# One of 96 gathered tiles per loop turn copied row by row, by SyncE and ScalarE

## The chip, the cores and the metric

The kernel runs on 1 core of one Trainium2 chip. The metric is the device time of one launch in microseconds (us), as the median of several runs. The core has five engines that run their own instruction streams and meet only at semaphores: TensorE (PE; PEld is its weight load), VectorE (DVE), ScalarE (ACT), GpSimd (POOL) and SyncE (SP). SP has no arithmetic here: it waits, loads registers and issues DMAs. A suffix q (SPq, ACTq) marks an instruction of an engine's sequencer.

## What is computed

A graph layer: rows of x are normalised and clipped at zero, each of 6,250 nodes takes the features of its 32 neighbours one after the other through an LSTM with 128 hidden units, and the last hidden state is projected and added to x.

```python
h = jnp.maximum(_layernorm(x, axis=-1), 0.0)
seq = h[dst].reshape(6250, 32, 128)          # dst is edge_index[1]
def step(carry, x_t):
    h, c = carry
    gates = x_t @ w_ih.T + h @ w_hh.T + b_ih + b_hh
    i, f, g, o = jnp.split(gates, 4, axis=-1)
    c = sigmoid(f) * c + sigmoid(i) * jnp.tanh(g)
    h = sigmoid(o) * jnp.tanh(c)
    return (h, c), None
(h_last, _), _ = jax.lax.scan(step, zeros, swapaxes(seq, 0, 1))
return x + h_last @ w_lin.T + b_lin
```

## The kernel before

The product of every node's feature with w_ih is made once, as a table `gate_table` in HBM with one row of 512 floats (2 KB, the four gates) per node. A step of the LSTM then needs, for each node, the table row of its neighbour of that step. The first step goes another way; the other 31 read the table.

**Tiles, groups, units.** The nodes are 48 tiles of 128 and a tail of 106. Four tiles make a group (12 groups, `BIG`), the tail is a thirteenth. A unit is one group in one step. The loop body `passes` takes two steps, so a pass is 26 units, k from 0 to 25: six full groups, the tail (k = 6), six full groups, and the same again (the second tail is k = 19). There are 16 passes (i from 0 to 15); the first and the last stand outside the hardware loop, 14 turns are in it (L249 to L253).

**Who does what in a unit.** PE brings the four gathered tiles of the group into PSUM with 16 transposes (`rows_in`, L526 to L533), and adds the hidden part with 12 matmuls of 512 columns (`hidden_in`, L535 to L545). Two sets of four PSUM banks alternate between units. ACT does, in this order: the output gate of unit k (L652), tanh of its cell (L662, which waits at L661 for `cell_ready`), the candidate and the forget gate of unit k + 1 (L633, L639), the rounding of h (L666) and the input gate of unit k + 1 (L643). DVE makes the products between (L865, L880, L894, L873, L899).

**Gathers.** POOL issues one indirect DMA per tile (L400): 128 rows of `gate_table` chosen by a column of `step_idx`. It works into a ring of 8 slots of `rows`, each one group. Ahead of a slot it waits until PE has used what was there (`rows_used`, L394). Semaphore `rows_landed` tells PE that a slot is full (L555). A pass has 24 full units, so 96 gathers. At the start of a step POOL also waits for the step's `step_idx` (L379).

**The tail** is copied by SP, one DMA per row. For each step SP runs `load_steps`: it waits until PE has used all rows of the step before last (L334), loads `step_idx` (L338), asks for the byte offsets of the next tail (`load_starts`, L302), and in `copy_tail` reads 16 offsets at a time into registers (L321) and issues one DMA of 2 KB per row (L326), 106 in a step. It waits at L315 for its offsets and at L317 for the tail buffer. At the end SP stores the output (L349, L352).

Of the kernel before, what the change touches and what calls it, by code (L numbers as in the profile page):

```python
# [15 lines left out]
TAIL_IDX_SLOT = 24  # L16
LAST_ASKED = 2
LOADED = 16


FORGET, INPUT, OUTPUT, CAND = range(4)
# [55 lines left out]
def lstm_gnn(nc, x, steps, tail_steps, w_ih_t, w_hh_t, b_ih, b_hh, w_lin_t, b_lin, out):  # L77
# [13 lines left out]
    SLOTS = 8  # L91
    FIRST_SLOT = SLOTS - full_tiles * dim // (TPG * gates)
    TAIL_AT = BIG // 2
    sched = Schedule([*range(TAIL_AT), BIG, *range(TAIL_AT, BIG)], BIG, n_steps)
    assert 2 * BIG % SLOTS == 0
# [5 lines left out]
    tail_starts = nc.dram_tensor("tail_starts", (n_steps, P), I32, kind="Internal").ap()  # L101

    with ExitStack() as ctx:
        def sb(name, shape, dt=F32):
# [53 lines left out]
        tail_idx = sb("tail_idx", [n_steps, P], I32)  # L158
        row_starts = sb("row_starts", [1, 2, P], I32)

        cell = sb("cell", [P, GROUPS + 2, W])
# [3 lines left out]
        first_feat = sb("first_feat", [P, 2, W])  # L165
        tanh_c = sb("tanh_c", [P, 2, W])
        h_tail = sb("h_tail", [P, tail])
        ps = ctx.enter_context(nc.psum_tensor("ps", [P, 8, 512], F32))
# [48 lines left out]
        tail_starts_stored = sem("tail_starts_stored")  # L217
        row_starts_loaded = [sem(f"row_starts_loaded{s}") for s in range(2)]
        tails_cleared = sem("tails_cleared")
        gathers_cleared = sem("gathers_cleared")  # L220
        cand_summed = sem("cand_summed")
        forget_summed = sem("forget_summed")
# [15 lines left out]
        out_ready = sem("out_ready")  # L238
        out_stored = sem("out_stored")

        def width(g):
            return W if g < BIG else tail

# [5 lines left out]
        def passes(eng, body):  # L249
            body(0)  # L250
            with eng.Fori(1, sched.passes - 1) as i:
                body(i)
            body(sched.passes - 1)  # L253

        def raw_unit(i, k):

# [11 lines left out]
        @block.sync  # L268
        def _(sp):

            xv = x[0:full_tiles * P, :].rearrange("(n p) d -> p n d", p=P)
            for c, (t0, t1) in enumerate(x_chunks):
                sp.dma_start(x_sb[:, t0:t1, :], xv[:, t0:t1, :]).then_inc(x_loaded[c], 16)
                if c == 0:

                    sp.dma_start(step_idx[:, 0, :], steps[0:1, :, :].rearrange("a p n -> p (a n)")
                                 ).then_inc(idx_loaded[0], 16)
                    n0, even = full_tiles * P, tail - tail % 16
                    sp.dma_start(x_sb[0:even, full_tiles, :], x[n0:n0 + even, :]).then_inc(x_loaded[len(x_chunks)], 16)
                    sp.dma_start(x_sb[even:tail, full_tiles, :], x[n0 + even:n_nodes, :]  # L280
                                 ).then_inc(x_loaded[len(x_chunks)], 16)
            sp.dma_start(step_idx[:, 1, :], steps[1:2, :, :].rearrange("a p n -> p (a n)")).then_inc(idx_loaded[1], 16)
            sp.dma_start(tail_idx[:, :], tail_steps).then_inc(tail_idx_loaded, 16)
            sp.dma_start(w_hh_sb[:, :], w_hh_t).then_inc(weights_loaded, 16)
            sp.dma_start(w_lin_sb[:, :], w_lin_t).then_inc(weights_loaded, 16)

            def store_tile(t, k, n):
                sp.wait_ge(table_row_ready, t + 1)
                sp.dma_start(table[bass.ds(t * P, n), :], table_rows[0:n, k, :]).then_inc(table_stored[k], 16)

            with sp.Fori(0, full_tiles // 4) as c:
# [15 lines left out]
            table_bytes = table.bitcast(U8).rearrange("(a n) b -> a (n b)", a=1)  # L307

            def copy_tail(i, s):

                t = 2 * i + s
                if not (isinstance(i, int) and t == n_steps - 1):
                    load_starts(t + 1, 1 - s)
                sp.wait_ge(row_starts_loaded[s], 16 * (i + s))
                sp.sem_inc(tails_cleared, 1)  # L315

                wait_from_one(sp, tail_used, t - 1)  # L317
                sp.sem_inc(tails_cleared, 1)
                for r0 in range(0, tail, LOADED):
                    r1 = min(r0 + LOADED, tail)  # L320
                    _, starts = nc.values_load_multi_w_load_instructions(  # L321
                        row_starts[:, s, r0:r1], engines=[mybir.EngineType.SP],
                        min_val=0, max_val=(n_nodes - 1) * ROW,
                        skip_runtime_bounds_check_because="the DMA itself checks the address of the row")
                    for r, start in zip(range(r0, r1), starts):
                        sp.dma_start(tail_rows[r:r + 1, s, :].bitcast(U8), table_bytes[:, bass.ds(start, ROW)]  # L326
                                     ).then_inc(tail_landed[s], 16)

            def load_steps(i):
                for s in range(2):  # L330
                    if isinstance(i, int) and i == 0 and s == 0:
                        continue

                    wait_from_one(sp, rows_used, sched.full(i, sched.width * s) - sched.full_width)  # L334
                    if isinstance(i, int) and 2 * i + s == 2:
                        wait_from_one(sp, tail_used, 1)
                    if not (isinstance(i, int) and i == 0):
                        sp.dma_start(step_idx[:, s, :], steps[bass.ds(2 * i + s, 1), :, :].rearrange("a p n -> p (a n)")  # L338
                                     ).then_inc(idx_loaded[s], 16)
                    copy_tail(i, s)  # L340

            passes(sp, load_steps)

# [12 lines left out]
        def _(pool):  # L356
# [16 lines left out]
            def gather(i):  # L373
                for k in range(sched.body):
# [22 lines left out]
                        pool.wait_ge(first_transposed, BIG // (SLOTS - FIRST_SLOT) * (slot - FIRST_SLOT + 1))  # L397
                    pool.sem_inc(gathers_cleared, 1)
                    for j in range(TPG):
                        pool.indirect_dma_start(  # L400
                            rows[:, slot, j, :], None, table,
                            bass.IndirectOffsetOnAxis(
                                ap=step_idx[:, s, g * TPG + j:g * TPG + j + 1].bitcast(U32), axis=0),
                        ).then_inc(rows_landed[slot], 16)
# [4 lines left out]
        def _(pe):  # L409
# [99 lines left out]
            def gate_sums(i):  # L509
                for k in range(sched.body):  # L510
# [14 lines left out]

                    def rows_in(q):  # L526
                        tiles = ([(tail_rows[0:tail, s, :], tail)] if is_tail
                                 else [(rows[:, slot, j, :], P) for j in range(TPG)])
# [18 lines left out]
                    if is_tail:  # L547
                        if first_step:
                            pe.wait_ge(first_tail_landed, 16)
                        else:  # L550
                            pe.wait_ge(tail_landed[s], 16 * tail * (i + s))
                    else:

                        uses = (2 * BIG // SLOTS) * i + (sched.full(0, k) - BIG) // SLOTS + 1
                        pe.wait_ge(rows_landed[slot], 16 * TPG * uses)  # L555

                    wait_from_one(pe, cand_active, unit - 1)
                    last = rows_in(CAND)
# [32 lines left out]
        def _(act):  # L591
# [72 lines left out]
            def round_h(i, k):  # L664
                act.wait_ge(h_computed, sched.unit(i, k) + 1)
                nc.scalar.activation(h_hi[:, sched.group(k), :], ps[:, 4 * (k % 2) + OUTPUT, :], ACT.Copy  # L666
                                     ).then_inc(h_hi_ready, 1)

            def activations(i):
                if isinstance(i, int) and i == 0:  # L670
                    activate_cand(0, 0)
                    activate_input(0, 0)
                for k in range(sched.body):
                    activate_output(i, k)
                    tanh_cell(i, k)
                    following = sched.following(i, k)
                    if following:
# [313 lines left out]
```

## Time and profile before

| | us |
|---|---|
| Time, median of 3 runs | 1983.31 (1981.4 to 1984.21) |
| The profiled execution, its own time | 1980.9 |
| Its span, first to last instruction | 1979.1 |
| PE busy | 1887.1 (95%) |
| POOL busy | 1455.4 (74%) |
| ACT busy | 1422.4 (72%) |
| DVE busy | 1362.2 (69%) |

The span is the stretch of the profiled execution between its first and last instruction; the execution's own time is 1.8 us longer. Register, branch, semaphore and DMA-issuing instructions are not counted as busy, so SP has no busy time at all in this table, however many DMAs it issues. PE's busy share counts matmul records that overlap their neighbours' pipeline time. "issue" as a releaser means that the engine waited for nothing that the profile shows.

### The profile page before, as it was taken

What the parts mean: (1) busy time and instruction counts of PE and PEld (TensorE: products, weight loads), DVE (VectorE), ACT (ScalarE), POOL (GpSimd) and SP (SyncE); (2) the same over time, 40 slices, a digit from 0 to 9 for tenths busy, and PEclk for the clock granted to TensorE, in tenths of its full rate; (3) what the DMA queues carried; (4) which work ended last, traced back from release to release, by engine and by line L of the source; (5) the groups of instructions that cost most, each with busy time, mean ns of one, the idle gap of its engine ahead of it and who ended that gap; (6) DMA issues with size and microseconds to landing.
All of it is one profiled execution on the core that took longest, in us unless ns stands there. A gap on an engine that the chain in (4) does not pass through costs nothing.

```text
span 1979.1 us, 41226 instructions
## 1 busy us (share of the span) xinstructions
PE 1887.1 (95%) x11166; PEld 1543.0 (78%) x11166; DVE 1362.2 (69%) x2388; ACT 1422.4 (72%) x2549; POOL 1455.4 (74%) x1543
## 2 busy tenths in 40 slices
PE   8789999999999999999999999999999999999998
PEld 3357788888888888777777787777887778887787
DVE  8667667776777676666666666666666666666665
ACT  6666777777777777777777777777777777777775
POOL 6746777777777777777777777777777777777774
PEclk9999999999999999999999999999999999999999
DMA  9746777777777777777777777777777777777776
GB/s 292 239 119 195 213 216 215 215 213 215 214 215 215 214 214 214 214 214 215 214 215 214 214 214 214 214 215 214 214 215 214 214 214 213 215 215 213 215 224 179
DMA packets 152408, 422.13 MB, mean 213 GB/s; under 512 B 33684, under 2 KB 46408, under 8 KB 152288
## 3 DMA queue, kind: packets, MB, share of 16 engines
q0 software_dynamic: 120656, 393.58, 67.2%
q1 hardware_dynamic: 31482, 27.17, 4.4%
q14 instruction: 104, 0.85, 0.1%
q10 hardware_dynamic: 150, 0.27, 0.1%
q8 instruction: 16, 0.26, 0.1%
HBM read 404.84 MB, written 16.06 MB: 213 GB/s over the span
## 4 chain that ended last, share of the span: by engine, by line
POOL 50%; issue 21%; DVE 12%; PE 8%; ACT 7%; DMA 1%; POOLq 1%; DVEq 0%; ACTq 0%; SPq 0%
POOL rows L400 50%; DVE cell L880 3%; ACT cell L633 3%; ACT ps L627 3%; DVE h_lo L899 3%; DVE input_part L865 3%; PE ps L424 2%; PE ps L530 2%; PE ps L542 1%; PE ps L543 1%; PE ps L544 1%; DVE ps L873 1%; ACT tanh_c L662 1%; PE ps L469 1%; PE ps L484 0%
## 5 line engine op out<-in xcount | busy, mean ns | idle before, releaser
L400 POOL DMA_INDIRECT rows<-gate_table,step_idx x1488 | 1407.9, 946 | 480.7 <-issue 446.8
L530 PE MATMUL ps<-ident,rows 128*128 128x128 f32 x5952 | 790.1, 274 | 52.6 <-DMA rows<-gate_table,step_idx 37.9
L530 PEld LDWEIGHTS ps<-ident,rows 128*128 128x128 f32 x5952 | 683.2, 141 | 199.7 <-issue 85.1
L627 ACT ACTIVATE ps<-ps,bias_cols 128x512 f32<-128x512 f32 (+1 forms) x1235 | 758.8, 636 | 56.0 <-PE ps L544 45.3
L542 PE MATMUL ps<-h_hi,w_hh_hi 128*128 128x512 f32 x1488 | 653.8, 439 | 0.0
L543 PE MATMUL ps<-h_lo,w_hh_hi 128*128 128x512 f32 x1488 | 589.0, 396 | 0.0
L544 PE MATMUL ps<-h_hi,w_hh_lo 128*128 128x512 f32 x1488 | 586.4, 394 | 0.0
L662 ACT ACTIVATE tanh_c<-cell 128x512 f32<-128x512 f32 (+1 forms) x416 | 252.0, 606 | 429.9 <-DVE cell L880 429.6
L894 DVE TENSOR_TENSOR ps<-ps,tanh_c 128x512 f32<-128x512 f32 x372 | 260.0, 699 | 276.9 <-ACT tanh_c L662 276.9
L873 DVE TENSOR_TENSOR ps<-ps,cell 128x512 f32<-128x512 f32 (+1 forms) x403 | 268.4, 666 | 197.6 <-ACT ps L627 197.6
L544 PEld LDWEIGHTS ps<-h_hi,w_hh_lo 128*128 128x128 f32 x1488 | 280.0, 188 | 69.1
L542 PEld LDWEIGHTS ps<-h_hi,w_hh_hi 128*128 128x128 f32 x1488 | 281.5, 189 | 35.0
L543 PEld LDWEIGHTS ps<-h_lo,w_hh_hi 128*128 128x128 f32 x1488 | 283.0, 190 | 32.8
L880 DVE TENSOR_TENSOR cell<-ps,input_part 128x512 f32<-128x512 f32 (+1 forms) x403 | 265.7, 659 | 42.5 <-DVE input_part L865 0.5
L633 ACT ACTIVATE cell<-ps,bias_cols 128x512 f32<-128x512 f32 (+1 forms) x416 | 269.2, 647 | 29.0 <-PE ps L469 14.3
L865 DVE TENSOR_TENSOR input_part<-ps,cell 128x512 f32<-128x512 f32 (+1 forms) x403 | 262.3, 651 | 34.1 <-ACT ps L627 33.2
L899 DVE TENSOR_TENSOR h_lo<-ps,h_hi 128x512 fp32r<-128x512 f32 x372 | 253.3, 681 | 14.9 <-ACT h_hi L666 14.9
L666 ACT ACTIVATE h_hi<-ps 128x512 fp32r<-128x512 f32 x372 | 221.8, 596 | 9.7 <-DVE ps L894 9.4
L365 POOL DMA_INDIRECT rows<-x,step_idx x48 | 45.9, 956 | 19.1 <-issue 14.0
L424 PE MATMUL ps<-w_ih_sb,feat 128*128 128x512 f32 (+1 forms) x98 | 50.6, 621 | 0.4 <-issue 0.3
L538 PE MATMUL ps<-h_tail,w_hh_sb 128*128 128x106 f32 x248 | 37.7, 275 | 0.0
L606 ACT ACTIVATE rows<-ps 128x512 f32<-128x512 f32 (+1 forms) x49 | 29.3, 597 | 9.6 <-DMA gate_table<-rows 7.0
(56 smaller groups left out, 365.8 us busy)
## 6 DMA issues: line engine op xcount, KB each, us to landing
tail_rows<-gate_table SPq DMA_DIRECT2D x3286, 2.0 KB
rows<-gate_table,step_idx POOLq DMA_INDIRECT x1488, 3.7
gate_table<-rows SPq DMA_DIRECT2D x49, 256.0 KB
out<-x_sb SPq DMA_DIRECT2D x12, 256.0 KB
x_sb<-x SPq DMA_DIRECT2D x3, 768.0 KB, 9.0
step_idx<-steps SPq DMA_DIRECT2D x32, 24.5 KB, 3.1
rows<-x,step_idx POOLq DMA_INDIRECT x48, 3.5
x_sb<-x SPq DMA_DIRECT2D x1, 512.0 KB, 5.3
```

Source lines behind the costliest of these rows:

```text
L400: pool.indirect_dma_start(rows[:, slot, j, :], None, table, bass.IndirectOffsetOnAxis(ap=step_idx[:, s, g * TPG + j:g * TPG + j + 1].bitca ...
L530: last = nc.tensor.matmul(ps[:, base + q, j * P:j * P + m], src[:, q * hid:(q + 1) * hid], ident[0:m, 0:m], start=(j == 0), stop=first_ste ...
L542: nc.tensor.matmul(acc, hi, h_hi[:, g, 0:n], start=False, stop=False, skip_group_check=True)
L543: nc.tensor.matmul(acc, hi, h_lo[:, g, 0:n], start=False, stop=False, skip_group_check=True)
L544: return nc.tensor.matmul(acc, lo, h_hi[:, g, 0:n], start=False, stop=True, skip_group_check=True)
L627: return nc.scalar.activation(bank, bank, ACT.Sigmoid, bias=bias_cols[:, q:q + 1])
L633: nc.scalar.activation(cell[:, GROUPS + k % 2, 0:n], ps[:, 4 * (k % 2) + CAND, 0:n], ACT.Tanh, bias=bias_cols[:, CAND:CAND + 1]).then_inc( ...
L662: nc.scalar.activation(tanh_c[:, k % 2, 0:n], cell[:, g, 0:n], ACT.Tanh).then_inc(tanh_c_ready, 1)
L865: product = nc.vector.tensor_tensor(input_part[:, buf, 0:n], gate, cand, ALU.mult)
L873: nc.vector.tensor_tensor(gate, gate, cell[:, g, 0:n], ALU.mult).then_inc(forget_part_done, 1)
L880: nc.vector.tensor_tensor(cell[:, g, 0:n], ps[:, 4 * buf + FORGET, 0:n], input_part[:, buf, 0:n], ALU.add).then_inc(cell_ready, 1)
L899: nc.vector.tensor_tensor(h_lo[:, g, :], ps[:, 4 * (k % 2) + OUTPUT, :], h_hi[:, g, :].bitcast(F32), ALU.subtract).then_inc(h_lo_ready, 1)
```

## The change

In passes 1 to 15, the last tile of unit k = 15 (the third unit of the second step) is no longer gathered by POOL. POOL's loop skips it, and the slot of that unit then holds three tiles. The tile's 128 rows go into `copied_rows`, a buffer that is otherwise used only in the first step: rows 0 to 63 are issued by SP, rows 64 to 127 by ACT, one 2 KB DMA each. Offsets of the tile's rows come from `copied_starts`, which SP loads once per pass at the end of its pass.

SP issues 32 of its rows behind each of its two tails per pass, in two blocks of 16 (a register load and 16 DMAs). Ahead of the first of them it waits for the offsets and until PE has used the tile of the pass before. At the end of a pass it waits until ACT has read its offsets (`act_starts_read`) and loads the next ones. ACT does its part between the output gate and the tanh of a unit: in five units of a pass a register load of up to 16 offsets ("read"), in sixteen units four DMAs ("issue"). The ones behind unit 15 stand in one pass, the ones ahead of it in the next. PE waits at unit 15 for `copied_by_sp` and `copied_by_act`.

```diff
+    COPIED_UNIT, COPIED_TILE = 15, TPG - 1
+    SP_ROWS = P // 2
...
+            def load_copied_starts(i):
+                sp.dma_start(copied_starts[:, :], tail_starts[bass.ds(n_steps + i, 1), :]
+                             ).then_inc(copied_starts_loaded, 16)
+
+            def copy_rows(i, s):
+
+                if s == 0:
+                    sp.wait_ge(copied_starts_loaded, 16 * i)
+                    sp.sem_inc(tails_cleared, 1)
+
+                    sp.wait_ge(rows_used, sched.full(i - 1, COPIED_UNIT) + 1)
+                    sp.sem_inc(tails_cleared, 1)
+                half = SP_ROWS // 2
+                for r0 in range(half * s, half * (s + 1), LOADED):
+                    _, starts = nc.values_load_multi_w_load_instructions(
...
+                    for r, start in enumerate(starts, r0):
+                        sp.dma_start(copied_rows[r:r + 1, :].bitcast(U8), table_bytes[:, bass.ds(start, ROW)]
+                                     ).then_inc(copied_by_sp, 16)
...
                     copy_tail(i, s)
+                    if not (isinstance(i, int) and i == 0):
+                        copy_rows(i, s)
+                if isinstance(i, int) and i == 0:
+                    load_copied_starts(1)
+                elif not isinstance(i, int):
+
+                    sp.wait_ge(act_starts_read, i)
+                    sp.sem_inc(tails_cleared, 1)
+                    load_copied_starts(i + 1)
...
                     for j in range(TPG):
+                        if is_copied(i, k) and j == COPIED_TILE:
+                            continue
                         pool.indirect_dma_start(
...
+                        if is_copied(i, k):
+                            pe.wait_ge(copied_by_sp, 16 * SP_ROWS * i)
+                            pe.wait_ge(copied_by_act, 16 * (P - SP_ROWS) * i)
...
+            copy_units = [k for k in range(sched.body) if not sched.is_tail(k) and k != COPIED_UNIT]
+            copy_work, r0 = {}, SP_ROWS
+            for units, blocks in (([k for k in copy_units if k > COPIED_UNIT], (16, 12)),
+                                  ([k for k in copy_units if k < COPIED_UNIT], (16, 16, 4))):
+                for block in blocks:
+                    copy_work[units.pop(0)] = ("read", r0, r0 + block)
+                    for r in range(r0, r0 + block, TPG):
+                        copy_work[units.pop(0)] = ("issue", r, r + TPG)
+                    r0 += block
...
+                for r in range(r0, r1):
+                    act.dma_start(copied_rows[r:r + 1, :].bitcast(U8), table_bytes[:, bass.ds(starts_read[r], ROW)]
+                                  ).then_inc(copied_by_act, 16)
...
                     activate_output(i, k)
+                    copy_rows(i, k)
                     tanh_cell(i, k)
```

On SP, in the loop body, from the last block of the first step's tail (L326 `tail_rows`, 10 rows) to the second step. Before:

```order
65 L338 ISA
66 L338 DMA step_idx<-steps 128x49
67 L302 ISA
68 L302 DMA row_starts<-tail_starts 1x128
```

With the change, where `first_feat` is the buffer that holds the copied rows:

```order
65 L367 DMA tail_rows<-gate_table 1x2048 x10
66 L338 ISA
67 L342 TENSOR_LOAD copied_starts
68 L347 DMA first_feat<-gate_table 1x2048 x16
69 L342 TENSOR_LOAD copied_starts
70 L347 DMA first_feat<-gate_table 1x2048 x16
71 L379 ISA
72 L379 DMA step_idx<-steps 128x49
```

Two blocks of 16 rows stand between a tail and the `step_idx` of the next step; two more stand behind the second tail of a pass.

On ACT, at the top of the loop body, units 0 and 1. Before:

```order
243 L627 ACTIVATE ps<-ps,bias_cols 128x512
244 L247 REGISTER_ALU
245 L662 ACTIVATE tanh_c<-cell 128x512
...
252 L627 ACTIVATE ps<-ps,bias_cols 128x512 x2
253 L662 ACTIVATE tanh_c<-cell 128x512
```

With the change:

```order
252 L688 ACTIVATE ps<-ps,bias_cols 128x512
253 L756 TENSOR_LOAD copied_starts
254 L263 REGISTER_ALU
255 L723 ACTIVATE tanh_c<-cell 128x512
...
262 L688 ACTIVATE ps<-ps,bias_cols 128x512 x2
263 L765 DMA first_feat<-gate_table 1x2048 x4
264 L723 ACTIVATE tanh_c<-cell 128x512
```

A register load or four DMAs come between the output gate (the last of the two L627, now L688) and the tanh (L662, now L723).

## Rows read from the trace of the kernel before

**Rows 1.** The page, part 4: chain that ended last, by engine.
```profile
POOL 50%; issue 21%; DVE 12%; PE 8%; ACT 7%; DMA 1%; POOLq 1%; DVEq 0%; ACTq 0%; SPq 0%
```

**Rows 2.** Timeline of POOL: start, duration, instruction, idle before; mid-run and its end.
```profile
499.29 0.95 POOL L400 DMA_INDIRECT rows<-gate_table,step_idx  x1 [0.30 <-issue]
500.54 0.95 POOL L400 DMA_INDIRECT rows<-gate_table,step_idx  x1 [0.30 <-issue]
...
1954.86 0.95 POOL L400 DMA_INDIRECT rows<-gate_table,step_idx  x1 [0.30 <-issue]
1956.11 0.95 POOL L400 DMA_INDIRECT rows<-gate_table,step_idx  x1 [0.30 <-issue]
```

**Rows 3.** Waits of POOL over the span: total us, times, longest.
```profile
POOL rows L400 <- issue: 446.8, 1464, 0.7
POOL rows L400 <- PE ps L458: 17.8, 1, 17.8
POOL rows L400 <- PE ps L530: 16.0, 23, 5.3
```

**Rows 4.** Timeline of SP: start, stretch, instruction; passes 1 and 2, later one turn.
```profile
127.54 0.36 SPq L338 DMA_DIRECT2D step_idx<-steps  x1
...
129.90 42.67 SPq L326 DMA_DIRECT2D tail_rows<-gate_table  x106
187.88 0.36 SPq L338 DMA_DIRECT2D step_idx<-steps  x1
...
190.18 42.83 SPq L326 DMA_DIRECT2D tail_rows<-gate_table  x106
248.17 0.37 SPq L338 DMA_DIRECT2D step_idx<-steps  x1
...
305.34 0.36 SPq L338 DMA_DIRECT2D step_idx<-steps  x1
...
1003.01 0.36 SPq L338 DMA_DIRECT2D step_idx<-steps  x1
1003.57 0.23 SPq L302 DMA_DIRECT2D row_starts<-tail_starts  x1
1005.31 42.91 SPq L326 DMA_DIRECT2D tail_rows<-gate_table  x106
1063.28 0.36 SPq L338 DMA_DIRECT2D step_idx<-steps  x1
...
1065.65 42.81 SPq L326 DMA_DIRECT2D tail_rows<-gate_table  x106
1123.00 0.36 SPq L338 DMA_DIRECT2D step_idx<-steps  x1
```

**Rows 5.** SP's loop branch, L251, between 1047 and 1053: count, duration, first and last start.
```profile
L251 SPq COMPARE_BRANCH  x1: 53/53/53, 1048.3 to 1048.3; - x1
L251 SPq FUSED_REGOPS  x1: 55/55/55, 1052.0 to 1052.0; - x1
```

**Rows 6.** The instructions that use row_starts and L326: ns min/median/max.
```profile
L321 SPq TENSOR_LOAD <-row_starts x217: 1132/1234/1436, 68.9 to 1883.6; - x109
L326 SPq DMA_DIRECT2D tail_rows<-gate_table x3286: 224/228/287, 70.2 to 1887.9; - x194
```

**Rows 7.** Waits of SP's queue over the span.
```profile
SPq L338 <- PE ps L530: 354.4, 29, 15.5
```

**Rows 8.** Timeline of ACT, one unit.
```profile
963.53 1.36 ACT L627 ACTIVATE ps<-ps,bias_cols 128x512 f32<-128x512 f32 x2 [0.40 <-PE ps L544]
965.81 0.63 ACT L662 ACTIVATE tanh_c<-cell 128x512 f32<-128x512 f32 x1 [0.91 <-DVE cell L880]
```

**Rows 9.** ACT's own DMAs at the start, and the register step L631 in the unit above.
```profile
L594 ACTq DMA_DIRECT2D bias<-b_hh x1: 236/236/236, 1.9 to 1.9; - x1
L593 ACTq DMA_DIRECT2D bias<-b_ih x1: 634/634/634, 1.2 to 1.2; - x1
...
L631 ACTq ALU_OP  x1: 35/35/35, 965.8 to 965.8; - x1
```

**Rows 10.** Part 6 of the page: KB each, us to landing.
```profile
rows<-gate_table,step_idx POOLq DMA_INDIRECT x1488, 3.7
...
step_idx<-steps SPq DMA_DIRECT2D x32, 24.5 KB, 3.1
```

**Rows 11.** Timeline of PE: start of unit 15 of the last pass.
```profile
1915.01 1.07 PE L530 MATMUL ps<-ident,rows 128*128 128x128 f32 x8
```

**Rows 12.** Busy us by stretch: PE, PEld, DVE, ACT, POOL, clock, DMA share, GB/s.
```profile
82.30:86.70 4.40, 0.00 (x0) 0.00 (x0) 2.08 (x4) 4.39 (x8) 3.22 (x4) 1.00 0.69 226
86.70:93.50 6.80, 4.07 (x8) 2.26 (x9) 3.79 (x12) 1.31 (x3) 5.28 (x6) 0.50 0.72 214
```

More of the change, by code:

```diff
@@ L18 @@
 LOADED = 16
+COPIED_COLUMN = 11
 FORGET, INPUT, OUTPUT, CAND = range(4)
@@ L100, in lstm_gnn @@
     ROW = gates * 4
-    tail_starts = nc.dram_tensor("tail_starts", (n_steps, P), I32, kind="Internal").ap()
+    n_starts = n_steps + n_steps // 2
+    tail_starts = nc.dram_tensor("tail_starts", (n_starts, P), I32, kind="Internal").ap()
     with ExitStack() as ctx:
@@ L157, in lstm_gnn @@
         tail_rows = sb("tail_rows", [P, 2, gates])
-        tail_idx = sb("tail_idx", [n_steps, P], I32)
+        tail_idx = sb("tail_idx", [n_starts, P], I32)
         row_starts = sb("row_starts", [1, 2, P], I32)
+        copied_starts = sb("copied_starts", [1, P], I32)
         cell = sb("cell", [P, GROUPS + 2, W])
@@ L165, in lstm_gnn @@
         first_feat = sb("first_feat", [P, 2, W])
+        copied_rows = first_feat[:, 0, :]
         tanh_c = sb("tanh_c", [P, 2, W])
@@ L219, in lstm_gnn @@
         tails_cleared = sem("tails_cleared")
+        copied_starts_loaded = sem("copied_starts_loaded")
+        act_starts_read = sem("act_starts_read")
+        copied_by_sp = sem("copied_by_sp")
+        copied_by_act = sem("copied_by_act")
+        copies_cleared = sem("copies_cleared")
         gathers_cleared = sem("gathers_cleared")
@@ L239, in lstm_gnn @@
         out_stored = sem("out_stored")
+        table_bytes = table.bitcast(U8).rearrange("(a n) b -> a (n b)", a=1)
         def width(g):
@@ L253, in passes, with is_copied @@
             body(sched.passes - 1)
+        def is_copied(i, k):
+            return k == COPIED_UNIT and not (isinstance(i, int) and i == 0)
         def raw_unit(i, k):
@@ L306, in _ @@
                 sp.wait_ge(table_stored[k], 16 * len(range(k, n_tiles, 4)))
-            table_bytes = table.bitcast(U8).rearrange("(a n) b -> a (n b)", a=1)
+            def load_copied_starts(i):
[10 more added lines that the diff above has]
+                    _, starts = nc.values_load_multi_w_load_instructions(
+                        copied_starts[:, r0:r0 + LOADED], engines=[mybir.EngineType.SP],
+                        min_val=0, max_val=(n_nodes - 1) * ROW,
+                        skip_runtime_bounds_check_because="the DMA itself checks the address of the row")
+                    for r, start in enumerate(starts, r0):
+                        sp.dma_start(copied_rows[r:r + 1, :].bitcast(U8), table_bytes[:, bass.ds(start, ROW)]
+                                     ).then_inc(copied_by_sp, 16)
             def copy_tail(i, s):
@@ L527, in rows_in @@
                         tiles = ([(tail_rows[0:tail, s, :], tail)] if is_tail
-                                 else [(rows[:, slot, j, :], P) for j in range(TPG)])
+                                 else [(copied_rows if is_copied(i, k) and j == COPIED_TILE else rows[:, slot, j, :],
+                                        P) for j in range(TPG)])
                         for j, (src, m) in enumerate(tiles):
@@ L552, in gate_sums @@
                     else:
-                        uses = (2 * BIG // SLOTS) * i + (sched.full(0, k) - BIG) // SLOTS + 1
-                        pe.wait_ge(rows_landed[slot], 16 * TPG * uses)
+                        tiles_a_pass = TPG * (2 * BIG // SLOTS)
+                        tiles = TPG * ((sched.full(0, k) - BIG) // SLOTS + 1)
+                        if slot == slot_of(COPIED_UNIT) and not (isinstance(i, int) and i == 0):
+                            tiles_a_pass -= 1
+                            tiles += k < COPIED_UNIT
+                        pe.wait_ge(rows_landed[slot], 16 * tiles_a_pass * i + 16 * tiles)
+                        if is_copied(i, k):
+                            pe.wait_ge(copied_by_sp, 16 * SP_ROWS * i)
+                            pe.wait_ge(copied_by_act, 16 * (P - SP_ROWS) * i)
                     wait_from_one(pe, cand_active, unit - 1)
@@ L667, in round_h, with copy_rows @@
                                      ).then_inc(h_hi_ready, 1)
+            copy_units = [k for k in range(sched.body) if not sched.is_tail(k) and k != COPIED_UNIT]
[7 more added lines that the diff above has]
+                    r0 += block
+            assert r0 == P
+            starts_read = {}
+            def copy_rows(i, k):
+                after = k > COPIED_UNIT
+                if k not in copy_work or (isinstance(i, int) and (i == 0 and not after or i == sched.passes - 1 and after)):
+                    return
+                what, r0, r1 = copy_work[k]
+                if what == "read":
+                    if r0 == SP_ROWS:
+                        act.wait_ge(copied_starts_loaded, 16 * (i + 1))
+                        act.sem_inc(copies_cleared, 1)
+                        act.wait_ge(rows_used, sched.full(i, COPIED_UNIT) + 1)
+                        act.sem_inc(copies_cleared, 1)
+                    _, starts = nc.values_load_multi_w_load_instructions(
+                        copied_starts[:, r0:r1], engines=[mybir.EngineType.Activation],
+                        min_val=0, max_val=(n_nodes - 1) * ROW,
+                        skip_runtime_bounds_check_because="the DMA itself checks the address of the row")
+                    starts_read.update(zip(range(r0, r1), starts))
+                    if r1 == P:
+                        act.sem_inc(act_starts_read, 1)
+                    return
+                for r in range(r0, r1):
+                    act.dma_start(copied_rows[r:r + 1, :].bitcast(U8), table_bytes[:, bass.ds(starts_read[r], ROW)]
+                                  ).then_inc(copied_by_act, 16)
             def activations(i):
@@ L975 @@
         "steps": steps,
-        "tail_steps": np.ascontiguousarray(steps[:, :, -1]),
+        "tail_steps": np.concatenate([steps[:, :, -1], steps[1::2, :, COPIED_COLUMN]]),
         "w_ih_t": np.ascontiguousarray(reorder(L0_gnn_w_ih).T),
```

1 line of the change is left out of this document (added).

## The prediction

> **What bounds the kernel now.** I read the chain that ended last, then POOL's timeline, then the waits, and last SP's timeline, which the table of busy engines does not show at all. PE is busy 95% of the span, but the chain puts 50% on POOL and 21% on "issue" [rows 1]. The reader is to see in POOL's timeline that the gathers come at an even beat, 1.25 us from start to start, mid-run and at the very end [rows 2]. POOL waits for PE only 16.0 us in 23 places of the whole span [rows 3]. So from about 200 us on POOL runs without a stop: 96 gathers x 1.251 = 120.1 us per pass. PE could go faster: between 248.17 and 305.34 us, while POOL still had a ring of full slots ahead of it, a step took 57.2 us (the wait of L338 opens once per step, on PE's use of rows) against 60.27 us from 1003.01 to 1063.28 [rows 4]. PE's own pace is thus 2 x 57.2 = 114.4 us per pass. A gather less is worth its 1.25 us, if nobody else is late.
>
> **Who else works to a period.** SP. It is free while it waits at L338, 354.4 us in 29 places, on average 12.2 us per step [rows 7]. Its work in a turn is read from SP's timeline [rows 4]. The step that begins at 1003.01 issues its last tail row at 1005.31 + 42.91 = 1048.2, so 45.2 us. Then comes the branch to the loop's head: it is taken at 1048.3 and the first instruction behind it is at 1052.0 [rows 5], so 3.7 us in which SP does nothing and nobody can use it. The next step runs from 1063.28 to 1065.65 + 42.81 = 1108.5, again 45.2 us. With some 0.2 us ahead of the turn's first DMAs that is 45.2 + 3.7 + 45.2 + 0.2 = 94.3 us of work in a turn of 120.0 us (1003.01 to 1123.00); 25.7 us are free.
>
> **The change, part by part.**
> POOL: one gather of 96 goes, 95 x 1.251 = 118.8 us per pass, 1.25 us less in each of 15 passes, 18.8 us in all.
> SP: 64 rows per pass in four blocks of 16. One block is one register load, 1.23 us by its median [rows 6] and 0.04 us around it, and 16 rows. A row costs more than its 228 ns of issue [rows 6], as a register move and gaps go with it: 106 rows with six loads between them took 42.81 us [rows 4], so (42.81 - 6 x 1.27) / 106 = 0.332 us. A block is 1.27 + 16 x 0.332 = 6.6 us, four are 26.3 us. Two waits with their counters, one more wait and the load of `copied_starts` are DMAs and register steps like those between 1003.01 and 1005.31, and I put 0.7 us on them (0.3 to 1.0). SP's turn becomes 94.3 + 26.3 + 0.7 = **121.3 us**. That is more than POOL's 118.8, and more than the 120.1 of the kernel before. Nothing hides it: SP's free 25.7 us are used up, and the 64th row of SP is what PE waits for at unit 15.
> Could SP be late without harm? It may lag by the distance between its work and its use, once, but a period that is too long eats any distance. SP's other products have room (the tail of the first step is done about 15 units ahead, `step_idx` a whole step), the copied tile has the least: it is the last thing SP issues in a pass.
> Transfers: the tile's bytes are the same 256 KB by another queue; I cost that at nothing, as the DMA share stands at 0.72 [rows 12].
> ACT: 16 units of a pass get four DMAs. Its one-row DMAs at the start took 236 and 634 ns [rows 9]; with the move, and SP's 0.332 us as price, four are 1.3 us. Five units get a register load of 1.23 us. The room between the output gate and the tanh: the two gates run from 963.53 for 1.36 us, so the second begins at about 964.23, and the tanh begins at 965.81, held by DVE's cell [rows 8]. That leaves 1.58 us, 1.5 without the wait's own steps. ACT's sequencer goes on while an activation runs: L631 is passed at 965.8, with the tanh of 0.63 us only just begun at 965.81 [rows 8, 9]. So 1.3 us fits in 1.5 us and costs nothing; if that cover were gone, see the second rival.
> How much ACT's issues slow SP's no row can tell. Lower bound 0. Upper bound: each of 64 holds SP up for one issue of 0.228 us [rows 6], 14.6 us per pass; or even 0.4 us each, which is the difference of ACT's two one-row DMAs, 634 and 236 ns, of which the slower was issued with SP at work [rows 9]. I take 0, since SP's median in the main loop is a steady 228 ns and looks like a cost of its own instruction, and keep some of it for the range.
>
> **The sum.** SP's chain from pass 1: its second step begins at 187.88 (the first is done, with its 13.2 us more, at 129.90 + 42.67 + 13.5 = 186.1, just ahead). Its last tail row was at 190.18 + 42.83 = 233.0 [rows 4], so now its last copied row is at 246.2. From there one turn after another, without any wait: + 14 x 121.3, less the last turn's missing branch 3.7 and about 0.6 for loads that the last pass does not make, gives 1940.1. A row must land: 3.1 and 3.7 us are the landings the page has, both for larger DMAs [rows 10]; I take 2.5 us. Unit 15 of the last pass then starts at 1942.6. Before it was at 1915.0 [rows 11], and 64.1 us later the span ended. The last step is paced by its own projection work, not by POOL, whose last gather is at 1956 [rows 2], so I keep the 64.1: a span of 2006.7, 27.6 us more, that is 1980.9 + 27.6 = 2008.5 for the profiled execution. The median of the runs lies 2.4 us above the profiled one, so 2011. When would the stall be seen first? PE is ready for unit 15 at its pace of 114.4, SP every 121.3: from the third pass on PE stands about 6.9 us at unit 15 of every pass, and POOL, ACT and DVE stand with it.
> A side effect: PE idle from 82.3 to 86.7 us was followed by a stretch at half clock (0.50, the 1.2 GHz level) until 93.5 [rows 12]. A stall of 6.9 us can bring this each pass; PE has those very microseconds to spare, so only the last pass can pay, some 2 us. It is in the range.
>
> **Rivals.**
> *SP is not the bound, POOL stays it* (the other side: faster). Then 1983.3 - 18.8 = 1964.5. It decides at a turn of about 119.3 us on SP: (1942.6 - 1915.0) / 14 = 2.0 us below my 121.3 nothing is lost, and below that the gain begins. It would need the 3.7 us at the branch to vanish, or blocks of 6.1 us in place of 6.6. Against: the added instructions are of the same two kinds as those that I timed. By the Trainium skill (DMA: Bandwidth & Descriptors, section "Issuing engines are not separate DMA queues") the time a sequencer takes to initiate a DMA "is usually small relative to the DMA itself"; by that rule SP's added rows would be next to free and this rival would be the outcome. The rows have SP at 94.3 of 120.0 us with issue alone.
> *ACT's issues are not hidden.* If the sequencer cannot issue while the output gate runs, 0.66 + 1.3 = 2.0 us stand in a room of 1.5 us, 0.5 us in each of 21 units, 10.5 us per pass. On PE's pace that is 124.9 us, 3.6 more than SP's, and about 14 x 3.6 = 50 us more: 2061. For it speaks that no DMA of ACT amid activations is in the trace; against it L631.
> *SP and ACT hinder each other at issue.* 0.1 us per DMA of ACT makes 6.4 us per pass and 2011 + 90 = 2101; the full 0.23 us makes 2216.
> *A draw.* SP's turn between 119 and 119.5: 1980 to 1986.
>
> **How the numbers follow.** SP as the bound with little hindrance 0.61 (1995 to 2040); hindrance of SP and ACT 0.14 (2040 to 2216); ACT not hidden 0.08 (2061); draw 0.05; POOL still the bound 0.12 (1964.5). I leave the faster case out at the low end and the worst of the hindrance at the high end: 1983 to 2085 holds about 0.8. Faster than before by over 0.2% (about what a measurement of this kernel can tell from no change): 0.13; within: 0.04; slower: 0.83.
>
> **What would show it.** In the new profile SP's wait at its `step_idx` line is gone save in the first passes, and its starts are about 121.3 us apart per turn. PE's transposes of unit 15 wait some 7 us in 13 passes. POOL shows waits for PE of several us per pass in place of an even beat. ACT's tanh still waits for DVE, as before. I am wrong if SP still waits at L338's successor in the main loop, if POOL's beat is unbroken, or if the gap between output gate and tanh has grown beyond 1.6 us. A turn clearly above 122 us with SP never waiting is hindrance: SP's issue would then be above its 228 ns.

## The result

The changed kernel takes 2001.02 us (median of 4 runs, 1996.93 to 2004.35), the kernel before 1982.36 us (4 runs beside it): a ratio of 1.0093, 95% interval 1.0070 to 1.0115. It is slower by 18.7 us, where POOL was relieved of 18.8 us of gathers. The profiled execution took 2004.35 us, its span is 2002.5 us.

The chain that ended last, by engine and by line, on the page of the changed kernel, which stands against [rows 1]:

```profile
SPq 60%; issue 18%; PE 9%; DVE 7%; ACT 4%; DMA 1%; DVEq 0%; ACTq 0%
SPq L367 34%; SPq L362 11%; SPq L347 11%; SPq L342 3%; PE ps L583 2%; DVE cell L980 2%; ACT ps L688 2%; DVE h_lo L999 2%; DVE input_part L965 2%; ACT cell L694 1%; PE ps L476 1%; PE ps L595 1%; PE ps L596 1%; PE ps L597 1%; DMA gate_table<-rows 1%
```

POOL's 50% are gone from it, and an engine without any busy time holds 60%: the rows of the tail (L367), the register loads (L362, L342) and the copied rows (L347) of SP. SP's timeline over one turn, against [rows 4]:

```profile
976.91 0.36 SPq L379 DMA_DIRECT2D step_idx<-steps  x1
977.47 0.25 SPq L322 DMA_DIRECT2D row_starts<-tail_starts  x1
979.30 43.18 SPq L367 DMA_DIRECT2D tail_rows<-gate_table  x106
1023.98 11.55 SPq L347 DMA_DIRECT2D first_feat<-gate_table  x32
1035.73 0.36 SPq L379 DMA_DIRECT2D step_idx<-steps  x1
1036.28 0.24 SPq L322 DMA_DIRECT2D row_starts<-tail_starts  x1
1038.04 42.52 SPq L367 DMA_DIRECT2D tail_rows<-gate_table  x106
1081.94 11.83 SPq L347 DMA_DIRECT2D first_feat<-gate_table  x32
1094.03 0.22 SPq L329 DMA_DIRECT2D copied_starts<-tail_starts  x1
1097.75 0.36 SPq L379 DMA_DIRECT2D step_idx<-steps  x1
```

Between one line and the next there are only register loads and semaphore steps; the 3.5 us ahead of the last row are the branch to the loop's head. There is no wait left. The turn is 120.8 us here. Over twelve turns, from the start of this load in pass 2 to pass 14, the same timeline has

```profile
251.77 0.37 SPq L379 DMA_DIRECT2D step_idx<-steps  x1
...
1702.55 0.36 SPq L379 DMA_DIRECT2D step_idx<-steps  x1
```

so (1702.55 - 251.77) / 12 = 120.9 us. This way of taking a turn is used in the table further down. The waits of SP's queue say the same: of 354.4 us [rows 7] one wait of 2.5 us is left, in pass 1.

```profile
SPq L379 <- PE ps L527: 14.0, 1, 14.0
SPq L379 <- PE ps L583: 2.5, 1, 2.5
```

PE waits where it was expected to, at the copied tile. This is the start of unit 15 in pass 7, on PE's timeline, and PE's waits for this tile over the whole span (total, times, longest):

```profile
976.33 0.90 PE L583 MATMUL ps<-ident,rows 128*128 128x128 f32 x3 [3.72 <-DMA first_feat<-gate_table]
```

```profile
PE ps L583 <- DMA first_feat<-gate_table: 34.1, 11, 5.8
```

POOL is in front and is now held up by PE, first mid-run by 2.80 us behind the same stall, then in total (against the 16.0 us of [rows 3]):

```profile
979.50 0.95 POOL L452 DMA_INDIRECT rows<-gate_table,step_idx  x1 [0.30 <-issue]
983.25 0.94 POOL L452 DMA_INDIRECT rows<-gate_table,step_idx  x1 [2.80 <-PE ps L583]
```

```profile
POOL rows L452 <- PE ps L583: 49.0, 97, 4.3
```

### The profile page after: what moved, and what is told of

Same layout as the page of the kernel before. It is cut to its first block, busy times and chain, and to the rows that moved or that the text cites. A ratio compares the mean times of both kernels' runs of the same rounds, so it can differ in the third digit from the quotient of the medians.

```text
span 2002.5 us, 45404 instructions
## 1 busy us (share of the span) xinstructions
PE 1889.3 (94%) x11166; PEld 1574.0 (79%) x11166; DVE 1354.9 (68%) x2388; ACT 1396.1 (70%) x2549; POOL 1443.5 (72%) x1528
## 4 chain that ended last, share of the span: by engine, by line
SPq 60%; issue 18%; PE 9%; DVE 7%; ACT 4%; DMA 1%; DVEq 0%; ACTq 0%
SPq L367 34%; SPq L362 11%; SPq L347 11%; SPq L342 3%; PE ps L583 2%; DVE cell L980 2%; ACT ps L688 2%; DVE h_lo L999 2%; DVE input_part L965 2%; ACT cell L694 1%; PE ps L476 1%; PE ps L595 1%; PE ps L596 1%; PE ps L597 1%; DMA gate_table<-rows 1%
## 5 line engine op out<-in xcount | busy, mean ns | idle before, releaser
L583 PE MATMUL ps<-ident,rows 128*128 128x128 f32 x5892 | 793.3, 275 | 50.3 <-DMA first_feat<-gate_table 34.1
L583 PEld LDWEIGHTS ps<-ident,rows 128*128 128x128 f32 x5892 | 696.4, 143 | 164.7 <-issue 40.9
L688 ACT ACTIVATE ps<-ps,bias_cols 128x512 f32<-128x512 f32 (+1 forms) x1235 | 752.2, 639 | 54.8 <-issue 27.8
L723 ACT ACTIVATE tanh_c<-cell 128x512 f32<-128x512 f32 (+1 forms) x416 | 252.0, 606 | 456.2 <-DVE cell L980 446.5
L980 DVE TENSOR_TENSOR cell<-ps,input_part 128x512 f32<-128x512 f32 (+1 forms) x403 | 265.7, 659 | 42.5 <-DVE input_part L965 0.5
L415 POOL DMA_INDIRECT rows<-x,step_idx x48 | 45.6, 950 | 19.0 <-issue 14.3
L583 PE MATMUL ps<-ident,tail_rows 106*128 106x106 f32 x127 | 27.1, 270 | 29.0 <-DVE h_lo L999 28.4
L583 PEld LDWEIGHTS ps<-ident,tail_rows 106*128 106x128 f32 x127 | 18.5, 147 | 37.4 <-DVE h_lo L999 32.3
```

Of the source, the lines that this page charges most:

```text
L688: return nc.scalar.activation(bank, bank, ACT.Sigmoid, bias=bias_cols[:, q:q + 1])
L980: nc.vector.tensor_tensor(cell[:, g, 0:n], ps[:, 4 * buf + FORGET, 0:n], input_part[:, buf, 0:n], ALU.add).then_inc(cell_ready, 1)
```

## The experiments

Two questions. Is it SP's turn that costs the time, or what ACT does, or the transfer of the rows? And can the split be set so that the change pays?

**All of SP's single rows gone.** One DMA of 64 fixed rows per pass stands in their place; PE's count for `copied_by_sp` follows.

```diff
             def copy_rows(i, s):
...
-                for r0 in range(half * s, half * (s + 1), LOADED):
...
+                    sp.dma_start(copied_rows[0:SP_ROWS, :], table[0:SP_ROWS, :]).then_inc(copied_by_sp, 16)
```

> SP's 64 single rows per pass are replaced by one DMA of 64 fixed table rows (so the tile's first half is not the asked one), ACT's half stays as in the changed kernel. Theory 1, SP's turn is too long: SP is free again some 25 us per turn, POOL's 95 gathers of 1.251 us set the pace, 1982.4 - 18.8 = about 1964 us. Theory 2, ACT's issues or its longer program cost the time: nothing is taken from ACT, so the time stays near 2001 us.

Measured: 1962.18 us, ratio 0.9902 (0.9885 to 0.9918). All of ACT's 64 rows are still there, so the loss is on SP's side; whether it is SP's time or the rows themselves is left to the third experiment.

**All of ACT's single rows gone.** Here too one DMA of 64 fixed rows stands in their place, and the register loads go with the rows.

```diff
-                    _, starts = nc.values_load_multi_w_load_instructions(
-                        copied_starts[:, r0:r1], engines=[mybir.EngineType.Activation],
...
-                for r in range(r0, r1):
-                    act.dma_start(copied_rows[r:r + 1, :].bitcast(U8), table_bytes[:, bass.ds(starts_read[r], ROW)]
+                    act.dma_start(copied_rows[SP_ROWS:P, :], table[SP_ROWS:P, :]).then_inc(copied_by_act, 16)
```

> ACT's 64 single rows and its five register loads per pass are replaced by one DMA of 64 fixed table rows (so the tile's second half is not the asked one); SP's half stays. Theory 1: SP's turn stays 121 us and the time near 2001 us. Theory 2: with ACT relieved, about 1964 us. Theory 3, ACT's issues slow those of SP: SP's turn falls by up to several us, and the time by 14 us per us of turn.

Measured: 2005.08 us, ratio 1.0117 (1.0100 to 1.0134), and SP's turn 121.0 us against 120.9. ACT's rows neither cost the time nor slow SP down. Theory 2 and theory 3 fall for this split of the rows. What ACT's rows do to PE's own pace shows in the wait for the copied tile, which is longer without them, 61.7 us in 12 places:

```profile
PE ps L583 <- DMA first_feat<-gate_table: 61.7, 12, 7.2
```

That is 5.1 us per stall, against 3.1 us in the changed kernel: with ACT relieved PE comes to unit 15 earlier and stands longer, at the same time in total.

**SP relieved elsewhere.** The copied tile is untouched, the tails have fewer single DMAs.

```diff
-                for r0 in range(0, tail, LOADED):
-                    r1 = min(r0 + LOADED, tail)
+                for r0 in range(0, tail - 16, LOADED):
+                    r1 = min(r0 + LOADED, tail - 16)
...
+                sp.dma_start(tail_rows[tail - 16:tail, s, :], table[0:16, :]).then_inc(tail_landed[s], 16)
```

> The copied tile stays as in the changed kernel, both halves by single rows; of each tail the last 16 rows come in one DMA of 16 fixed table rows instead of 16 single rows (so those rows are not the asked ones). SP's turn loses 2 x (16 x 0.332 + 1.27 - 0.3) = 12.6 us, to 108.4 us. Theory 1: POOL sets the pace, about 1964 us, although the copied tile itself is brought just as in the changed kernel. Theory 2, and any theory in which it is the single rows of the copied tile or their landing that cost: near 2001 us.

Measured: 1964.19 us, ratio 0.9914 (0.9897 to 0.9930). The copied rows arrive just as before, one by one; only the engine that issues them has less to do: its two tails take 36.5 and 36.3 us in place of 43.2 and 42.5, so 12.9 us less per turn for an expected 12.6. That rules out the transfer or landing of the copied rows as the cause and leaves SP's total. SP waits again, for PE 68.3 us and for ACT's reading of its offsets 65.7 us:

```profile
SPq L380 <- PE ps L584: 68.3, 16, 7.1
SPq L390 <- ACTq L757: 65.7, 14, 6.0
```

**More rows on SP.**

```diff
-    SP_ROWS = P // 2
+    SP_ROWS = 72
...
-                                  ([k for k in copy_units if k < COPIED_UNIT], (16, 16, 4))):
+                                  ([k for k in copy_units if k < COPIED_UNIT], (16, 12))):
```

> SP copies 72 rows and ACT 56. SP's turn grows by 8 x 0.332 us and two short register loads of 4 offsets, about 0.55 us each: 121.0 + 3.8 = 124.8 us. Theory 1, the turn of SP is the period: 2001 + 14 x 3.8 = 2054 us, and SP never waits for PE in the main loop. If it is anything that ACT does, the time falls below 2001 us, since ACT has fewer rows and a register load less in a pass.

Measured: 2056.94 us, ratio 1.0374 (1.0356 to 1.0391), SP's turn 124.8 us as expected and without a wait. The slope is (2056.94 - 2001.02) / (124.8 - 120.9) = 14.3 us of time per us of turn, the 14 turns of the forecast.

**Fewer rows on SP, first try.**

```diff
-    SP_ROWS = P // 2
+    SP_ROWS = 56
...
-                                  ([k for k in copy_units if k < COPIED_UNIT], (16, 16, 4))):
+                                  ([k for k in copy_units if k < COPIED_UNIT], (16, 16, 12))):
```

> SP copies 56 rows and ACT 72 (five register loads and 18 units with four DMAs) in place of 64 and 64. Theory 1: SP's turn is 121.0 - 8 x 0.332 = 118.3 us, just below POOL's 118.8, and the time is 1964 to 1968 us, faster than before the change. Theory 2: ACT has two more units with DMAs, so 2001 us or more.

Measured: 2043.72 us, ratio 1.0309 (1.0291 to 1.0327). Theory 1 is wrong by 76 us. The time lies in theory 2's "2001 us or more", which names ACT as the cause but not how. SP waits now, so it is not its turn:

```profile
SPq L380 <- PE ps L584: 52.9, 16, 6.9
SPq L380 <- PE ps L528: 12.1, 1, 12.1
```

PE's timeline at unit 15, and ACT's issues of the same time, show why:

```profile
1121.29 0.90 PE L584 MATMUL ps<-ident,rows 128*128 128x128 f32 x3 [4.03 <-DMA first_feat<-gate_table]
```

```profile
1112.81 0.22 ACTq L766 DMA_DIRECT2D first_feat<-gate_table  x1
1113.13 0.87 ACTq L766 DMA_DIRECT2D first_feat<-gate_table  x3
1117.36 0.22 ACTq L766 DMA_DIRECT2D first_feat<-gate_table  x1
1117.68 0.85 ACTq L766 DMA_DIRECT2D first_feat<-gate_table  x3
```

With 72 rows at four per unit ACT is full up to unit 14. It issues its last four rows at 1117.36 to 1118.53, behind the output gate of unit 14, when PE has finished with that unit and wants unit 15 at 1121.29 - 4.03 = 1117.3. PE goes on 2.8 us after the last issue. It stands at unit 15 of every pass from 1 to 15, 62.0 us in all, and everything behind it. The turn of 122.8 us is 6.1 us above the 116.7 of the first experiment; the stall is 4.1 of them, and the rest was not taken apart (the mean granted clock is 0.963 here, 0.994 there).

```profile
PE ps L584 <- DMA first_feat<-gate_table: 62.0, 15, 4.7
```

**The same split with the rows issued earlier.**

```diff
-            for units, blocks in (([k for k in copy_units if k > COPIED_UNIT], (16, 12)),
-                                  ([k for k in copy_units if k < COPIED_UNIT], (16, 16, 12))):
+            for units, blocks in (([k for k in copy_units if k > COPIED_UNIT], (16, 16)),
+                                  ([k for k in copy_units if k < COPIED_UNIT], (16, 16, 8))):
...
-                    for r in range(r0, r0 + block, TPG):
-                        copy_work[units.pop(0)] = ("issue", r, r + TPG)
+                    for r in range(r0, r0 + block, 6):
+                        copy_work[units.pop(0)] = ("issue", r, min(r + 6, r0 + block))
```

> The split of 56 and 72 rows again, but ACT issues six DMAs in a unit instead of four and so has its last row out at unit 11 instead of 14, and has read its last offsets at unit 9 instead of 11. Theory A, the split at 56 was slow (2044 us) because ACT's last rows were issued one unit ahead of their use and SP waited for ACT's reading: the time falls to 1964 to 1970 us, with SP's turn at 118.3 us. Theory B, it was slow because 72 DMAs are too much for ACT between its activations: six in a unit, 1.9 us, make it no faster than 2044 us.

Measured: 1965.46 us, ratio 0.9912 (0.9895 to 0.9928), SP's turn 118.6 us. That is theory A. With the same 72 rows on ACT the time is 78 us less when they are issued in fewer units and the last of them three units sooner. SP still never waits in the main loop, its turn is just under POOL's 118.8, and the chain of this kernel still goes through it:

```profile
SPq 65%; issue 18%; PE 7%; DVE 5%; ACT 3%; DMA 2%; ACTq 0%; DVEq 0%
```

So SP sets the pace here; it is only no longer slower than POOL.

**Longer register loads on SP.**

```diff
-LOADED = 16
+LOADED = 32
...
+                    r1 = min(r0 + LOADED, half * (s + 1))
```

> 64 rows each as in the changed kernel, but SP reads up to 32 offsets per register load in place of 16: 4 loads less per step. A load of 16 takes 1.23 us on SP and one of 4 takes 0.49 us on ACT, so about 0.25 us is fixed in each, with the gaps 0.32 us: SP's turn falls by 8 x 0.32 = 2.6 us to 118.4, just below POOL's 118.8. Theory 1: 1964 to 1970 us. If a long load costs more than in proportion, the turn stays at 120 us or above and the time above 1985 us.

Measured: 1963.54 us, ratio 0.9907 (0.9891 to 0.9924), SP's turn 117.8 us. With 64 and 64 rows, so with the change as it was made, eight register loads less per turn on SP take 37.5 us off and put the kernel 18.0 us ahead of the one before. This is the cleanest of the experiments: all rows are the asked ones, one by one and as many as before, and only SP's own time is changed. The turn fell by 3.1 us where I had put 2.6. The chain no longer holds SP:

```profile
DVE 31%; ACT 22%; issue 21%; POOL 13%; PE 9%; DMA 2%; ACTq 1%; DVEq 1%; POOLq 0%; SPq 0%
```

The loads themselves (ns min/median/max), of up to 32 offsets for the tail and of 32 for the copied rows:

```profile
L363 SPq TENSOR_LOAD <-row_starts x124: 1207/2119/2210, 69.5 to 1871.2; - x124
```

```profile
L343 SPq TENSOR_LOAD <-copied_starts x30: 2024/2084/2159, 170.7 to 1876.1; - x30
```

**Both together.** The diff is that of the last two, with `LOADED = 28`.

> As the run before, with up to 28 offsets per register load on SP (4 loads less per step). SP's turn is 118.3 - 2.6 = 115.7 us, clear of POOL's 118.8. Theory 1 with theory A: POOL sets the pace, 1962 to 1966 us, about 1% faster than before the change, and not faster than that however free SP is.

Measured: 1963.78 us, ratio 0.9911 (0.9895 to 0.9928). SP waits for PE again (52.0 us in 26 places), and nothing is gained over the two alone.

**The change at no cost.** The diffs of the first and the second experiment together.

> Both halves of the copied tile come in one DMA of 64 fixed table rows each (so they are not the asked rows); neither SP nor ACT issues single rows for it. POOL has its 95 gathers per pass. This is the change at no cost. If POOL's 18.8 us is all that the change can bring, the time is 1962 to 1965 us, no better than the runs in which SP and ACT do issue the rows. In the early passes, where POOL is ahead, a pass takes 114.4 us as in the kernel before; if ACT's rows are what makes it 116 to 117 us in the runs with them, it is 116 to 117 us there and 114.4 us here.

Measured: 1964.26 us, ratio 0.9907 (0.9890 to 0.9923). Taking one gather per pass from POOL brings 18 us, and not more, whoever copies the tile. Its chain has POOL in front again:

```profile
POOL 41%; issue 21%; DVE 17%; ACT 11%; PE 6%; DMA 2%; SPq 1%; POOLq 1%; DVEq 0%; ACTq 0%
```

The second half of the expectation came out too. The four early turns from pass 2 on take 457.7 us here (250.69 to 708.37 us), 114.4 each as in the kernel before; with ACT's rows, in the first experiment, they take 466.6 us (246.75 to 713.33 us), 116.6 each.

In one table, with SP's turn as above, the mean of twelve turns (the first and the last experiment are in it with fixed rows):

| Kernel | SP's turn, us | SP waits in the loop | time, us |
|---|---|---|---|
| 72 rows on SP | 124.8 | no | 2056.94 |
| the changed kernel, 64 | 120.9 | no | 2001.02 |
| 64, ACT's rows plain | 121.0 | no | 2005.08 |
| 56, ACT six per unit | 118.6 | no | 1965.46 |
| 64, loads of 32 | 117.8 | no | 1963.54 |
| 64, 16 tail rows in one DMA | 116.8 | yes | 1964.19 |
| 56, loads of 28 | 116.8 | yes | 1963.78 |
| 64, SP's rows plain | 116.7 | yes | 1962.18 |
| 64, both plain | 116.8 | yes | 1964.26 |
| 56, ACT four per unit | 122.8 | yes, for PE and ACT | 2043.72 |

Below POOL's 118.8 us the time does not follow the turn any more; above it, with SP never waiting, it follows at 14 us per us. Where SP waits, the turn is not its own work but that of the engines it waits for. A mean of 116.7 or 116.8 us lies below POOL's 118.8 because PE is faster as long as POOL still has full slots ahead of it: in the last experiment the four early turns take 114.4 us each and the last three of the twelve 119.1 ((1652.08 - 1294.88) / 3). The last row is the one where the wait for ACT's rows sets the turn. Only versions whose rows are all the asked ones count as better kernels: loads of 32, at 1963.54 us, is the fastest of them, within the noise of the other two.

## Why the prediction came out as it did

**Direction and cause: right.** Slower, because SP's turn passes POOL's. The forecast was 2011 us, 27.7 above the median of before; measured were 18.7 above. The range of 1983 to 2085 holds it.

**SP's turn.** Forecast 121.3 us, measured 120.9. A block of 16 copied rows has the price of a block of tail rows, as assumed: the issue of a copied row is 228 ns and its register load 1232 ns, by median, against 228 and 1234 [rows 6].

```profile
L347 SPq DMA_DIRECT2D first_feat<-gate_table x960: 224/228/281, 175.0 to 1935.1; - x192
```

```profile
L342 SPq TENSOR_LOAD <-copied_starts x60: 1132/1232/1277, 173.7 to 1928.9; - x60
```

The 0.4 us per turn are 5.6 us over 14 turns, more than the whole miss of 4.2 us in the span (2002.5 for 2006.7). The branch accounts for them: I took 3.7 us from a single turn, and over its 13 jumps to the loop's head it took 2.8 to 3.7 us in the changed kernel, 3.2 on average. The profiled execution is also the slowest of the four, 3.3 us above their median, where I had put the median 2.4 us above the profiled one. I took that from one pair of numbers; it is noise, and it is the larger part of the difference to 2011.

**The end.** Unit 15 of the last pass starts at 1938.56 us, forecast 1942.6, and 63.9 us later the span ends, forecast 64.1. Two terms in it partly offset each other. SP's last row was issued by 1935.3 us, 4.8 us ahead of the forecast 1940.1; the landing, for which I had put 2.5 us, is longer: in pass 7 the last row was issued by 973.11 us and PE went on at 976.33, 3.2 us later. In the last pass PE does not stand at unit 15 at all; it has other matmuls until then.

```profile
1938.56 0.49 PE L583 MATMUL ps<-ident,rows 128*128 128x128 f32 x3
1938.89 0.27 PE L583 MATMUL ps<-ident,first_feat 128*128 128x128 f32 x1
```

**Hindrance between SP and ACT at issue: the bound of 0 held.** I kept 0.14 for it. ACT's issues take 222 ns amid SP's 228, and SP's turn is the same with and without them (second experiment).

**ACT's issues are hidden: right, and by more than I had worked out.** I had them begin when the output gate begins. In the trace they begin while the input gate, the activation before it, still runs; the tanh waits for DVE as before.

```profile
1022.33 0.67 ACT L688 ACTIVATE ps<-ps,bias_cols 128x512 f32<-128x512 f32 x1
1022.59 0.22 ACTq L765 DMA_DIRECT2D first_feat<-gate_table  x1
1022.90 0.68 ACT L688 ACTIVATE ps<-ps,bias_cols 128x512 f32<-128x512 f32 x1
1022.91 0.85 ACTq L765 DMA_DIRECT2D first_feat<-gate_table  x3
1024.74 0.63 ACT L723 ACTIVATE tanh_c<-cell 128x512 f32<-128x512 f32 x1 [1.16 <-DVE cell L980]
```

The last of the four ends at 1023.76, 1.0 us ahead of the tanh. By an estimate from the same beat, 0.29 us per row, the last of six would end at about 1024.4, still ahead of the tanh, which agrees with the run of six per unit.

**The step that failed: "from the third pass on PE stands about 6.9 us at unit 15 of every pass".** It stands in 11 places for 34.1 us, 3.1 us each, in passes 4 to 14. The term that was wrong is that ACT's share "costs nothing": with ACT relieved (second experiment) the stall is 5.1 us, so ACT took 2.0 us of it. Its DMAs cost nothing, but its program became longer, and at the head of the loop ACT now stands:

```profile
1031.46 0.67 ACT L688 ACTIVATE ps<-ps,bias_cols 128x512 f32<-128x512 f32 x1
1034.20 0.66 ACT L688 ACTIVATE ps<-ps,bias_cols 128x512 f32<-128x512 f32 x1 [2.08 <-issue]
1035.59 0.64 ACT L723 ACTIVATE tanh_c<-cell 128x512 f32<-128x512 f32 x1 [0.72 <-issue]
```

Behind the 2.08 us comes the register load of unit 0, which here does hold the tanh up, by 0.72 us. So the pace that the other engines can keep is 116.6 us per pass (the early turns of the first experiment) and no longer 114.4. This had no effect on the time, since SP was the bound either way; the second experiment, with longer stalls and the same time, shows it. With SP out of the way it still costs nothing, as it stays under POOL's 118.8: with ACT's rows and a free SP the time is 1962.18 us, with neither 1964.26. The rest of the miss, 5.1 us per stall where 121.0 - 114.4 leaves 6.6, lies beside the clock, which comes next; how much of it the clock is, no run takes apart.

**The clock.** The stalls do bring half-clock stretches: from 975.3 to 982.2 us, beginning inside the stall of pass 7, the granted clock is 0.51, its 1.2 GHz level for nearly all of the stretch.

```profile
975.30:982.20 6.90, 5.87 (x23) 5.19 (x23) 1.31 (x3) 2.11 (x4) 3.92 (x5) 0.51 0.78 215
```

As forecast, PE pays for it from its own spare time: what it loses there it waits less at the next unit 15. Three stalls, of 1.10, 2.77 and 0.72 us (up to 1096.87, 1338.17 and 1700.61 us), are followed by a full clock (1.00 over the next 6 or 7 us), and the next stalls are the three longest, 4.62, 4.24 and 5.83 us. The others are followed by 0.53 to 0.76, and the next stalls are between 0.72 and 3.72 us.

**The rule of the Trainium skill** (DMA: Bandwidth & Descriptors, "Issuing engines are not separate DMA queues") that initiating is "usually small relative to the DMA itself" would have made this change a gain. The trace disagrees for single 2 KB rows on an engine that issues 276 of them in a turn: 0.33 us each are 92 of its 120.9 us. The part of the rule that issuing from several engines saves the sequencer's time is what one of the two ways out lives on: eight rows moved from SP to ACT, early enough, made the change pay. The other, longer register loads, does without it.

## What to carry to other kernels

An engine that only waits and issues DMAs has no busy time on the page, and can still be next in line as the bound: take its turn from its timeline, work plus loop branch, and set it against the period before giving it more. Work that is put on a second engine needs its lead as well as its room; four DMAs that fit between two activations are late if they are issued one unit ahead of their use. When a relief turns into a loss by a few us per turn, look for fixed costs in the turn of the new bound: here eight register loads fewer turned 0.9% slower into 0.9% faster.

## What the hardware showed that I had not expected

**A loop branch that changed its price.** ACT's branch to the head of the loop took 0.2 to 0.3 us at each of 13 jumps in the kernel before (here taken at 539.3, next instruction at 539.6) and 2.8 to 3.7 us in the changed one (here 1031.0 and 1034.1):

```profile
L251 ACTq COMPARE_BRANCH  x1: 45/45/45, 539.3 to 539.3; - x1
L251 ACTq FUSED_REGOPS  x1: 50/50/50, 539.6 to 539.6; - x1
```

```profile
L267 ACTq COMPARE_BRANCH  x1: 45/45/45, 1031.0 to 1031.0; - x1
L267 ACTq FUSED_REGOPS  x1: 50/50/50, 1034.1 to 1034.1; - x1
```

In the second experiment, where the loop body of ACT lacks the 64 rows and their loads, it is 0.2 us again (taken at 908.6, next at 908.8). SP's branch costs 3.0 to 3.9 us already before. The pages of the profiles also count the packets of the queue that brings instructions: before, changed, and the second and the last experiment, in this order:

```profile
q14 instruction: 104, 0.85, 0.1%
q14 instruction: 186, 1.52, 0.3%
q14 instruction: 119, 0.97, 0.2%
q14 instruction: 104, 0.85, 0.1%
```

With ACT's rows there are 67 packets more (186 against 119), and its branch is long; without them both go back. So instructions brought in again at each jump, once the loop body is too long, fit all of these, but no run here varied the length alone, and the mechanism is not shown.

**Register loads** have a fixed part: 1.23 us for 16 offsets and 2.08 us for 32 on SP, so by estimate from these two about 0.38 us fixed and 0.053 us per offset. ACT's shortest load, of four offsets, took 0.49 us.

**No trace of a shared limit at issue.** SP at one row per 0.33 us and ACT at four per 1.2 us beside it kept their medians of 228 and 222 ns.
